# Experts placed by size, and a block's transposes between the next block's gate and up sides

## What was changed

TensorE's transposes of block i-1 move from ahead of the gate side of block i to between its gate side and its up side, and the gate side first waits for the silu of block i-1, since it overwrites what that reads. The first three experts keep their places; the other five are placed by their number of blocks, the largest first. An expert at place p starts no earlier than at block 3(p-2). Weights are loaded, and everything made from them is kept, by place instead of by expert number; the loads of places 3 to 7 take the expert's number from a register.

```diff
+    FIXED = 3
+    PACE = 3
+    LARGE = 2 ** 12
...
-                sp.dma_start(stage[:, e % 2, 0:N1], w1[e]).then_inc(raw1_in[e % 2], 16)
+                sp.dma_start(stage[:, e % 2, 0:N1], w1[bass.ds(expert, 1)].rearrange("a p n -> (a p) n")).then_inc(raw1_in[e % 2], 16)
...
             def raw(e):
-                raw1(e)
+
+                if e == FIXED:
+                    sp.wait_ge(order_ready, 1)
+                expert = e if e < FIXED else sp.value_load(orderi[0:1, e - FIXED:e - FIXED + 1], min_val=0, max_val=E - 1)
+                raw1(e, expert)
                 sp.wait_ge(low2_ready, e - 1)
-                raw2(e)
+                raw2(e, expert)
...
                 link(dve.tensor_reduce(nblk[:, :], over[:, :, :], AX.X, ALU.add))
-                link(dve.tensor_tensor(cum[:, :, :], upto[:, :, :], nblk[:, :].unsqueeze(1).to_broadcast([P, E, E]), ALU.mult))
-                link(dve.tensor_reduce(bend[:, :], cum[:, :, :], AX.X, ALU.add))
-                link(dve.tensor_tensor(sstart[:, :], bend[:, :], nblk[:, :], ALU.subtract))
-                link(dve.tensor_scalar(sstart[:, :], sstart[:, :], float(P), None, ALU.mult))
+                link(dve.tensor_tensor(key[:, :], nblk[:, :], weight[:, 0, :], ALU.mult))
+                link(dve.tensor_tensor(key[:, :], key[:, :], weight[:, 1, :], ALU.add))
+                link(dve.tensor_tensor(ahead[:, :, :], key[:, :].unsqueeze(1).to_broadcast([P, E, E]),
+                                       key[:, :].unsqueeze(2).to_broadcast([P, E, E]), ALU.is_gt))
+                mark(dve.tensor_reduce(place[:, :], ahead[:, :, :], AX.X, ALU.add))
+                link(dve.tensor_tensor(ahead_n[:, :, :], ahead[:, :, :], nblk[:, :].unsqueeze(1).to_broadcast([P, E, E]), ALU.mult))
+                mark(dve.tensor_reduce(first[:, :], ahead_n[:, :, :], AX.X, ALU.add))
+                link(dve.tensor_tensor(at_place[:, :, :], place[:, :].unsqueeze(1).to_broadcast([P, E - FIXED, E]),
+                                       order_of[:, :].unsqueeze(2).to_broadcast([P, E - FIXED, E]), ALU.is_equal))
+                mark(dve.scalar_tensor_tensor(slack[:, :], place[:, :], float(PACE), first[:, :], ALU.mult, ALU.subtract))
+                link(dve.tensor_tensor(at_place[:, :, :], at_place[:, :, :], iota_e[:, :].unsqueeze(1).to_broadcast([P, E - FIXED, E]), ALU.mult))
+                mark(dve.tensor_tensor(ahead_n[:, :, :], ahead[:, :, :], slack[:, :].unsqueeze(1).to_broadcast([P, E, E]), ALU.mult))
+                link(dve.tensor_reduce(order[:, :], at_place[:, :, :], AX.X, ALU.add))
+                dve.tensor_copy(orderi[:, :], order[:, :]).then_inc(order_ready, 1)
+                link(dve.tensor_reduce(most[:, :], ahead_n[:, :, :], AX.X, ALU.max))
+                link(dve.scalar_tensor_tensor(most[:, :], most[:, :], float(PACE * (FIXED - 1)), slack[:, :], ALU.max, ALU.max))
+                link(dve.scalar_tensor_tensor(bstart[:, :], most[:, :], -float(PACE * (FIXED - 1)), first[:, :], ALU.add, ALU.add))
+                link(dve.tensor_scalar(sstart[:, :], bstart[:, :], float(P), None, ALU.mult))
...
                 link(dve.tensor_tensor(bge[:, :, :], iota_b[:, :].unsqueeze(2).to_broadcast([P, NB, E]),
-                                       bend[:, :].unsqueeze(1).to_broadcast([P, NB, E]), ALU.is_ge))
+                                       bstart[:, :].unsqueeze(1).to_broadcast([P, NB, E]), ALU.is_ge))
...
-                link(dve.tensor_scalar(bexp[:, :], bexp[:, :], float(E - 1), None, ALU.min))
+                link(dve.tensor_scalar(bexp[:, :], bexp[:, :], -1.0, None, ALU.add))
...
             for i in range(1, NB):
+                pe.wait_ge(silu_ready, i)
+                up_side(i, i % 3, e_up, 0)
                 trans_a(i - 1)
-                up_side(i, i % 3, e_up, 0)
                 if late(i, 2) is not None:
                     norm(late(i, 2))
                 up_side(i, i % 3, e_up, 1)
```

More of the change, by code:

```diff
@@ L99, in gated_attention_moe @@
         steps = sb("steps", [P, E, NT])
-        upto = sb("upto", [P, E, E])
+        weight = sb("weight", [P, 2, E])
         cmean = sb("cmean", [C + 1, NBATCH])
@@ L153, in gated_attention_moe @@
         nblk = sb("nblk", [P, E])
-        cum = sb("cum", [P, E, E])
-        bend = sb("bend", [P, E])
+        key = sb("key", [P, E])
+        ahead, ahead_n = over, steps
+        place = sb("place", [P, E])
+        first = sb("first", [P, E])
+        slack = sb("slack", [P, E])
+        most = sb("most", [P, E])
+        bstart = sb("bstart", [P, E])
         sstart = sb("sstart", [P, E])
+        order_of = sb("order_of", [P, E - FIXED])
+        at_place = stats[:, :, :].rearrange("p t s -> p (t s)")[:, 0:(E - FIXED) * E].rearrange("p (a e) -> p a e", e=E)
+        order = sb("order", [P, E - FIXED])
+        orderi = sb("orderi", [P, E - FIXED], i32)
         slotp = mid[:, NT - 1, 0:TOPK * NT * E].rearrange("p (k t e) -> p k t e", k=TOPK, e=E)
@@ L222, in gated_attention_moe @@
         parts_ready = sem("parts_ready")
+        order_ready = sem("order_ready")
         sqs_ready, norms_done, scales_ready, highs_ready, lows_ready = (
@@ L289, in _, with raw1, raw2 @@
         def _(sp):
-            def raw1(e):
+            def raw1(e, expert):
                 if e >= 2:
                     sp.wait_ge(low1_ready, KC * (e - 1))
-                sp.dma_start(stage[:, e % 2, 0:N1], w1[e]).then_inc(raw1_in[e % 2], 16)
-            def raw2(e):
-                sp.dma_start(stage[:, e % 2, N1:], w2[e]).then_inc(raw2_in[e % 2], 16)
+                sp.dma_start(stage[:, e % 2, 0:N1], w1[bass.ds(expert, 1)].rearrange("a p n -> (a p) n")).then_inc(raw1_in[e % 2], 16)
+            def raw2(e, expert):
+                sp.dma_start(stage[:, e % 2, N1:], w2[bass.ds(expert, 1)].rearrange("a p n -> (a p) n")).then_inc(raw2_in[e % 2], 16)
             sp.dma_start(ctx_wk[0:C, :], ctx_w).then_inc(ctx_in, 16)
@@ L303, in _ @@
             sp.dma_start(raws[:, NS:].rearrange("p (k f) -> p k f", k=KC), wu).then_inc(wu_in, 16)
[L304 to L307, removed]
+            raw1(0, 0)
+            raw2(0, 0)
+            raw1(1, 1)
+            raw2(1, 1)
             sp.dma_start(wd_sb[:, :, :], wd).then_inc(down_in, 16)
@@ L360, in _ @@
             pool.memset(before[:, :], 1.0)
-            pool.memset(upto[:, :, :], 1.0)
+            pool.memset(weight[:, 0, 0:FIXED], 0.0)
+            pool.memset(weight[:, 0, FIXED:], float(E))
             pool.memset(ones[:, :], 1.0)
@@ L368, in _ @@
             pool.iota(back_of[:, :], [[-1, NT]], base=T, channel_multiplier=-NT, allow_small_or_imprecise_dtypes=True)
+            pool.iota(weight[:, 1, 0:FIXED], [[-1, FIXED]], base=LARGE, channel_multiplier=0, allow_small_or_imprecise_dtypes=True)
+            pool.iota(weight[:, 1, FIXED:], [[-1, E - FIXED]], base=-FIXED, channel_multiplier=0, allow_small_or_imprecise_dtypes=True)
+            pool.iota(order_of[:, :], [[1, E - FIXED]], base=FIXED, channel_multiplier=0, allow_small_or_imprecise_dtypes=True)
             pool.iota(steps[:, :, :], [[0, E], [P, NT]], base=0, channel_multiplier=0,
@@ L374, in _ @@
             pool.affine_select(out=before[:, :], in_=before[:, :], compare_op=ALU.is_gt, fill=0.0,
-                               base=0, pattern=[[1, P]], channel_multiplier=-1)
-            pool.affine_select(out=upto[:, :, :], in_=upto[:, :, :], compare_op=ALU.is_ge, fill=0.0,
-                               base=0, pattern=[[1, E], [-1, E]], channel_multiplier=0).then_inc(consts, 1)
+                               base=0, pattern=[[1, P]], channel_multiplier=-1).then_inc(consts, 1)
             def gather(b):
```

## The computation

```python
logits = x @ router_w
top_logits, top_indices = jax.lax.top_k(logits, TOPK)          # TOPK = 2, E = 8
scores = jax.nn.softmax(top_logits, axis=-1)
...
for e in range(E):
    mask = (expert_ids == e)[:, None]
    f1 = permuted * mask @ w1[e]                               # 256 -> 2 x 512
    g, u = jnp.split(f1, 2, axis=-1)
    act = jax.nn.silu(g) * u
    out = out + jnp.where(mask, act @ w2[e], 0.0)              # 512 -> 256
...
combined = (unperm.reshape(T, TOPK, h) * scores[..., None]).sum(axis=1)
shared = jax.nn.silu(x @ w_gate) * (x @ w_up) @ w_down
return (combined + shared).reshape(b, s, h)
```

## Where the time went without the edit

| | us |
|---|---|
| time, median of 3 (230.16 to 231.22) | 230.52 |
| the profiled execution: its time | 231.13 |
| its span on the core | 229.4 |
| TensorE (PE) busy | 205.3 (90%) |
| VectorE (DVE) busy | 158.1 (69%) |
| ScalarE (ACT) busy | 130.0 (57%) |
| GpSimd (POOL) busy | 65.9 (29%) |
| share of TensorE in the chain that ended last | 68% |

### Profiler output for the unedited kernel

One profiled execution on the slowest core, in us unless ns is written; L12 is line 12 of the kernel. 1 busy time (PEld: TensorE's weight loads), 2 busy tenths in 40 slices (PEclk: granted clock), 3 DMA queues, 4 the chain that ended last, 5 costly groups with the idle time before them and its releaser, 6 DMA issues.

```text
span 229.4 us, 4090 instructions
## 1 busy us (share of the span) xinstructions
PE 205.3 (90%) x1155; PEld 127.2 (55%) x1156; DVE 158.1 (69%) x458; ACT 130.0 (57%) x215; POOL 65.9 (29%) x66
## 2 busy tenths in 40 slices
PE   7987579999999999999979996979979999999930
PEld 2653244545888445577746563546546665665620
DVE  1779899986689896994386768676587744544430
ACT  2338849456891555382967866786866344345320
POOL 6000000000000000462023655364455676523422
PEclk9999979999999999999999999999999999999995
DMA  6999500002026300497559479699535465462232
GB/s 170 409 425 425 226 0 0 0 1 94 1 91 240 129 0 11 194 213 175 189 151 326 74 184 233 90 246 188 98 69 71 71 106 97 74 93 25 28 44 24
DMA packets 21896, 30.32 MB, mean 132 GB/s; under 512 B 13778, under 2 KB 17234, under 8 KB 20466
## 3 DMA queue, kind: packets, MB, share of 16 engines
q1 hardware_dynamic: 17312, 23.75, 33.2%
q0 software_dynamic: 4416, 6.03, 17.4%
q10 hardware_dynamic: 146, 0.27, 0.4%
HBM read 21.39 MB, written 5.64 MB: 118 GB/s over the span
## 4 chain that ended last, share of the span: by engine, by line
PE 68%; DVE 16%; issue 5%; ACT 4%; DMA 3%; POOLq 1%; DVEq 1%; ACTq 0%
PE bank L1121 19%; PE bank L1192 11%; PE bank L1139 7%; PE bank L1176 5%; PE bank L1178 5%; PE bank L1177 5%; PE bank L1129 4%; PE bank L1012 4%; PE bank L1142 3%; DMA out_rows<-early,rows 3%; DVE early L802 1%; DVE xT_sb L772 1%; PE bank L1081 1%; DVE early L622 1%; PE bank L1092 1%
## 5 line engine op out<-in xcount | busy, mean ns | idle before, releaser
L1121 PE MATMUL bank<-w1h,mid 128*128 x184 | 59.0, 379 | 0.0
L380 POOL DMA_INDIRECT mid<-h_rows,rows x23 | 24.5, 1065 | 109.9 <-DVE rows L723 90.0
L405 POOL DMA_INDIRECT out_rows<-early,rows x23 | 37.7, 1639 | 48.4 <-DMA out_rows<-early,rows 37.0
L1121 PE MATMUL bank<-w1l,mid 128*128 x92 | 34.9, 379 | 0.0
L1192 PE MATMUL bank<-wd_sb,early 128*128 128x256 f32 x128 | 29.0, 382 | 0.5 <-DVE early L622 0.5
L1121 PEld LDWEIGHTS bank<-w1h,mid 128*128 128x128 f16 x184 | 18.4, 100 | 18.5
L984 ACT ACTIVATE early<-bank,y_f 128x256 f32<-128x256 f32 x23 | 10.9, 473 | 28.3 <-PE bank L1142 26.4
L1192 PEld LDWEIGHTS bank<-wd_sb,early 128*128 128x128 f32 x128 | 24.0, 190 | 4.6 <-DVE early L622 1.3
L802 DVE SCALAR_TENSOR_TENSOR early<-early,bank 128x512 f16<-128x512 f16 x23 | 15.8, 687 | 15.2 <-ACT early L979 15.2
L1176 PE MATMUL bank<-hTh,wsh 128*128 128x512 f16 x64 | 24.2, 379 | 0.4 <-DVE wsl L562 0.4
L772 DVE SCALAR_TENSOR_TENSOR xT_sb<-bank,act_e,sg 128x512 f32<-128x512 f32 x23 | 17.2, 748 | 10.7 <-PE bank L1121 10.5
(11 more groups left out here) (187 smaller groups left out, 317.1 us busy)
## 6 DMA issues: line engine op xcount, KB each, us to landing
stage<-in_w SPq DMA_DIRECT2D x8, 1024.0 KB, 5.8
stage<-in_w SPq DMA_DIRECT2D x8, 512.0 KB, 5.5
xT_sb<-in_xT SPq DMA_DIRECT2D x2, 512.0 KB, 6.1
x_sb<-in_x SPq DMA_DIRECT2D x2, 512.0 KB, 6.7
w1l<-in_wg SPq DMA_DIRECT2D x1, 1024.0 KB, 9.1
w1l<-in_wu SPq DMA_DIRECT2D x1, 1024.0 KB, 11.1
wd_sb<-in_wd SPq DMA_DIRECT2D x1, 1024.0 KB, 18.9
h_rows<-w2l SPq DMA_DIRECT2D x2, 512.0 KB, 2.6
```

Of the source, the lines that this page charges most:

```text
L380: pool.indirect_dma_start(out=xg[b % NX], out_offset=None, in_=h_dram, in_offset=bass.IndirectOffsetOnAxis(ap=rows[:, b:b + 1], axis=0)).t ...
L405: pool.indirect_dma_start(out=out, out_offset=bass.IndirectOffsetOnAxis(ap=rows[:, b:b + 1], axis=0), in_=ysb[b % 3], in_offset=None, comp ...
L1121: last = pe.matmul(bank[(0, 2)[side]][:, :], x_[s][:, k * P:(k + 1) * P], w_[:, bass.ds(e, 1), k, side * F:(side + 1) * F].rearrange("p a ...
```

## Expected

TensorE was taken to bound the kernel from the first block on; 230.5 us plus 2.5 net from the moved transposes plus 0.9 from the ordering gave about 233.8 us, 8 times in 10 between 230.0 and 236.2.

## Timing with the edit

Run time went up by 2.1%.

The changed kernel takes 236.06 us (median; 235.34 to 237.33) against 230.87 us for the kernel before (230.16 to 231.37) beside it: a ratio of 1.0214, 95% interval 1.0184 to 1.0245. It is slower by 5.2 us.

The account below looks back on a forecast made before the run.

Parts of the forecast that it names:

- The hole: Ahead of the down projection, TensorE waits for activations: some 0.35 us in each of 22 blocks, about 7.5 us.
- The direction: Whole kernel: slower by over 0.5%, chance 0.68; within 0.5%, 0.14; faster by over 0.5%, 0.18.
- the two sides of the trade: In the blocks: about 5 us back from waits for VectorE's product, about 7.5 us lost before down projections; net 2.5 lost.
- What came back: At the transposes: VectorE's product gets 1.30 us more, taking most of six waits (6.3 us) away, about 5 us back.
- The cost of the order by size: Ahead of the fourth sum: some twelve small VectorE instructions, about 2 us, of which about 0.9 us show.
- The way to the other side: Before the down projection: hole only 0.1 us as up side or norm matmuls cover nearly all conversions; about 227 us.

Follow-up runs that it names:

- the choice of the loads moved: The changed kernel with transposes put back and four VectorE instructions choosing the next expert's weights moved behind the shared expert's fourth sum; 231.59 us, ratio 1.0014.

## Afterwards

### Why the prediction was right, and where it was off

**The main cause.** With the transposes behind the whole gate side, the down projection waits in nearly every block for its own activations. From the transposes to the finished low part it takes some 2 us of ScalarE and VectorE (in one block after, transposes at 182.18, low part done at 184.14). Before, the gate side and the up side of the next block, twelve matmuls, ran on TensorE in that time; now only the up side, six. So TensorE's next work, the down projection, starts 0.37 us late, and the block goes from 4.33 to 4.80 us. With the transposes moved alone the kernel took 235.28 us against 230.97; with them put in the middle of the gate side, so that nine matmuls cover the conversion, the block was back at 4.34 us and the kernel took 228.00 us. Nothing else was changed between these two. The hole also rests on where the wait stands: the first eight matmuls of the down projection need the high part alone, finished at 183.42 in the same block, 0.72 us ahead of the low part, and wait for the low part with the rest. That waiting for the two parts apart would close the hole is argued from the trace; no run shows it.

**The direction and the two sides of the trade were right.** The forecast was that the product of VectorE would gain slack, that the conversion would lose it, and that the second weighs more, since it falls on every block and the first on six waits only. The trace after shows both: the waits for the product fell from 6.3 us to 1.4, and the down projection waited for the low part 19 times, where it had waited once. The forecast was 233.8 us with a range up to 236.2; 236.06 lies just inside, by 0.14 us, and the move was 5.2 us (interval 4.2 to 5.7) where 3.3 were forecast, which is below that interval.

**What was left out: the matmuls behind a hole run slower.** The hole itself was as forecast: 0.35 us per block and about 7.5 us in all were forecast, and it measured 0.37 us in a smooth block and 7.1 us over the 22. But the forecast put nothing for the eight matmuls that follow, whose first weight load is no longer ahead of them. They take 0.96 us instead of 0.87 in a smooth block, and 2.1 us more over the kernel. So the losing side is 9.2 us and not 7.5, and a smooth block is longer by 0.46 us.

**What came back was nearly as forecast.** About 5 us were forecast. The idle time that the list of waits gives to the transposes fell by 4.9 us (6.3 to 1.4), and their late starts, counted from start to start, by 5.6 (7.7 to 2.1). The block stage grew by 3.7 us (121.9 to 125.6), where the forecast's two sides leave 2.5. With the 0.8 us of the order by size, that is 4.5 of the 5.2 us of the measured times; the rest is inside their interval, and no trace assigns it.

**The cost of the order by size was right.** The forecast was 0.9 us, from added small VectorE instructions ahead of a sum that TensorE waits for, and nothing from the order itself. With the order alone the kernel took 231.81 us, 0.84 us above the kernel before (interval 0.4 to 1.5), its block stage was 121.9 us as before, and TensorE waited 0.78 us for that sum. When four of the added instructions were moved behind the sum the wait was 0.38 us. The two parts add up: 4.3 us for the transposes alone and 0.84 for the order alone, 5.15 us, against 5.2 measured for both. The agreement is closer than the intervals warrant: that of the transposes alone is 3.2 to 6.0 us.

**The way to the other side that the prediction named** was a hole of only 0.1 us, for about 227 us. The up side was too short for that. The hole went only with half of the gate side added to the cover; the waits for the product then came back in part (6.3 to 3.5 us), and the time was 228.00 us.

### What to carry to other kernels

A stage that is moved to give its input more time takes that time from its output: before moving it, lay both chains beside the work that covers them, from the same rows, and count the one that falls on every turn of the loop as often as the loop runs. Where the two slacks add up to a fixed amount, a place between the two ends can serve both: here three of the six gate matmuls ahead of the transposes gained 1.3% where all six cost 2%. Look, too, at which of its instructions a wait stands ahead of: here one wait for the last input holds back eight matmuls that don't read it (what parting it would bring was not measured). A short chain of small dependent instructions on an engine with idle time still costs what it delays on the engine that waits for the instruction behind it.

### What was not expected of the hardware

The stretch in which TensorE is granted the lower of its two clock levels near 30 us is not of the same length in every execution. In the windows 25 to 30, 30 to 35 and 35 to 40 us, with TensorE's busy time, granted clock (1.00 is 2.4 GHz, 0.50 is 1.2 GHz), DMA share and GB/s, the kernel before shows

```profile
25.00:30.00 5.00, 2.19 (x11) 1.00 0.28 95
30.00:35.00 5.00, 4.99 (x19) 0.66 0.00 0
35.00:40.00 5.00, 5.00 (x25) 1.00 0.00 0
```

and the profiled execution after

```profile
25.00:30.00 5.00, 2.46 (x12) 0.96 0.33 115
30.00:35.00 5.00, 4.71 (x15) 0.50 0.00 0
35.00:40.00 5.00, 5.00 (x21) 0.86 0.00 0
```

In both, TensorE had waited 2.8 us for VectorE just ahead of the transposes that begin near 30 us, and the granted clock falls behind that wait. In the second execution it stays low longer: 0.50 instead of 0.66 in the middle stretch, and 0.86 instead of 1.00 in the last. The first matmul of the shared expert starts at 34.37 us and at 35.46 us, and its fourth at 35.02 and 36.57: 1.55 us apart, of which 0.28 lie ahead of the transposes (30.01 and 30.29 us).

The other kernels show that the place of the low stretch counts, beside its length. The kernel has TensorE make twelve warm-up matmuls, whose results are not used, ahead of that wait. Counted from the first of them, the shared expert starts after 9.93 us in the kernel before, 10.75 in the kernel after and 9.68 with the order by size alone; in these three the clock is 0.96 to 1.00 from 25 to 30 us and 0.50 to 0.68 from 30 to 35. It starts after 9.2 us with the transposes alone, with the transposes in mid-gate and with the choice of the loads moved; there the clock is low from 25 to 30 us (0.50, 0.68 and 0.72) and 0.91 to 1.00 from 30 to 35, so that the slow matmuls fall where TensorE otherwise waits, and the wait shrinks from 2.8 us to 0.3, 1.1 and 1.5.

So the difference doesn't go with either part of the change, and one profile can carry 1 to 2 us of it. The Trainium skill, "TensorE: Matmul & The Clock Gate", section "What's actually happening", says that one kernel shows different numbers of slow matmuls in different runs. The traces here agree as far as they go: the kernel before and the one with the transposes alone differ only inside the blocks, and show 9.9 and 9.2 us well ahead of them.
